# Ones-tile warm-up of eleven products, reordered last head-pair handover and shorter closing steps in an eight-core graph-attention layer

## Chip, cores and metric

One Trainium2 chip, all 8 cores, one launch. Each core computes 256 of the 2048 output rows and nothing is exchanged between cores. The metric is the device time in microseconds of the slowest core; the runs of the kernel before give a median of 399.3 us (399.29 to 399.51, three runs).

## What is computed

```python
q = (x @ Wq).reshape(h, n, d); k = (x @ Wk).reshape(h, n, d); v = (x @ Wv).reshape(h, n, d)
a = einsum('hnd,hmd->hnm', q, k) * d ** -0.5 + adj + adj
mask = adj == 0
a = where(mask, 0, softmax(where(mask, -1e6, a)))
out = einsum('hnm,hmd->hnd', a, v).transpose(1, 0, 2).reshape(n, h * d) @ Wout
return layernorm(x + out)
```

Here n = 2048, d = 256, h = 8, all in fp32; `x` is 2048 x 256, `adj` is 2048 x 2048. The reshapes mix rows and columns: a head holds 256 rows of `x` in 8 column blocks, which is why weights appear as 8 blocks of 256.

## The kernel before, in words

**Tiling.** The 8 heads are taken in 4 pairs. A pair has 4 steps, a step has 2 of the 8 blocks of keys, so there are 16 steps (0 to 15; steps 12 to 15 are the last pair). fp32 accuracy comes from operands split into a high part (ScalarE, a copy that rounds) and a low part (VectorE or GpSimd, the difference), and three products for each tile: low x high, high x low, high x high (`product`, lines 582 to 584). An item of the schedule is a name and its indices:

- `q` queries, `g` queries times a block of Wk, `s` scores, `t` probabilities times x, `o` (`weigh`) the result times a block of Wv into `ot_acc`. `ot_acc` holds O^T of a pair in two parts, m = 0 and 1.
- `cut` (line 874, VectorE) subtracts each query's maximum from the scores, in place; `exp` (line 536, ScalarE) exponentiates; `hi` (line 544, ScalarE) and `lo` (line 879, VectorE in the last pair) split the probabilities into `pt`. Each step has four such chunks, c = 0 to 3.
- `ot` splits a finished part of O^T: high on ScalarE (line 572), low on VectorE (line 896). `start` (line 718) runs the output products of part 0, `out` (line 727) those of part 1; VectorE divides and adds them to `y` (line 908).
- `sum` (line 463) adds the exponentials and `sumfold` (line 468) folds them, both on GpSimd; `sums` transposes the folded sums on TensorE (line 751) and reduces them on VectorE (line 884); `denom` (lines 889 to 892) forms the reciprocals.

**What sets the order.** `schedule()` writes out one list, `ITEMS`. Every engine walks that same list in order and does its own share of each item, with semaphores between the engines. So the place of an item in the list is its place in the queues of ScalarE, VectorE, GpSimd and TensorE at once. The banks of the PSUM `ring` (5) and the counts on semaphores are numbered from the list. SyncE issues the loads, each in list order of `LOADS`.

**The start.** GpSimd writes an identity matrix `ident` (lines 429 to 431) and a small tile of ones (line 433); TensorE waits for both and multiplies `ident` by itself five times (line 758), each an fp32 product that the profile shows as two rows. Then come the first queries, unsplit fp32 (`first_query`, line 605): `("q", 0, 0)` needs the first 512 KB block that SyncE loads (`first[0]`: two operands of 256 KB), `("q", 0, 1)` the second one (`first[1]`). Each has 4 products, 8 rows. ScalarE's first split (line 526) also reads the second block.

**The handover to the last pair.** After the scores of step 15, TensorE finishes O^T of pair 2 (`o` of step 11), `start` and `out` of pair 2, and then `t` of step 12. Meanwhile VectorE and ScalarE prepare the chunks of step 12 (`cut`, `exp`, `hi`, `lo`) and split O^T of pair 2, in the order of the list.

**The end.** After step 15's `o`, the two parts of O^T of pair 3 are split, the output products run, and for each half of the rows VectorE adds (line 908), forms mean and variance (lines 915 and 916), adds epsilon (line 917), ScalarE takes the root (line 575), VectorE inverts and scales (lines 955 and 956), SyncE stores.

Of the kernel before, what the change touches and what calls it, by code (L numbers as in the profile page):

```python
# [13 lines left out]
P = 128  # L14
# [22 lines left out]
WARM_UP = 5  # L37
# [85 lines left out]
def schedule():  # L123

    items = prologue()
    for s in range(GROUPS, STEPS):
# [32 lines left out]
        if u < GROUPS - 1:  # L159
            items += halves(t + 1, 0, 1, 2, 3) + o  # L160
            if u < GROUPS - 2:
                items += [("cut", t + 2, c) for c in range(4)]
            if p == 1:
                items += splits(("wv", 2 * u + 2), ("wv", 2 * u + 3))
                if u == 1:
                    items += splits(("wout", 0))
        elif s < STEPS - 1:
            items += [("fold", p, BOTH)] + splits(("xt", 2 * p + 2), ("xt", 2 * p + 3))
            items += o[:3] + [("ot", p - 1, 0), ("top", p, BOTH), o[3], ("ot", p - 1, 1)]
        else:  # L170
            items += [("top", p, BOTH), ("denom", p - 1)] + o[:2] + [("shift", p, BOTH), ("cut", t + 1, 0), o[2],
                                                                     ("ot", p - 1, 0), ("exp", t + 1, 0),
                                                                     ("cut", t + 1, 1), o[3], ("ot", p - 1, 1)]
# [4 lines left out]
    items += [("exp", t, 1), ("start", last - 1), ("cut", t, 2), ("hi", t, 0), ("lo", t, 0), ("hi", t, 1), outs[last - 1][0]]  # L178
    items += [("lo", t, 1), ("cut", t, 3), ("exp", t, 2), ("exp", t, 3)] + outs[last - 1][1:] + halves(t, 2, 3)
    for t in range(last * GROUPS, STEPS):  # L180
        o = weighings(t)
        a = transfers(t, 0) + transfers(t, 1)
        if t > last * GROUPS:
            a = [a[0], a[2], a[1], a[3]]
        if t == last * GROUPS:
            items += [("arg", last)]
            for c in range(4):
                items += [a[c], ("cut", t + 1, c)] + ([("exp", t + 1, c - 1)] if c else [])
            items += [("exp", t + 1, 3)] + halves(t + 1, 0, 1, 2, 3)
            items += splits(("wout", 2 * last), ("wout", 2 * last + 1)) + sums_of(t) + o  # L190
            items += [("cut", t + 2, c) for c in range(4)]
        elif t < STEPS - 1:
            items += [a[0], ("exp", t + 1, 0), a[1], ("exp", t + 1, 1), a[2], ("exp", t + 1, 2), ("hi", t + 1, 0), a[3]]
            items += [("lo", t + 1, 0), ("exp", t + 1, 3)] + halves(t + 1, 1, 2, 3) + sums_of(t) + o
            if t < STEPS - 2:
                items += [("cut", t + 2, c) for c in range(4)]
        else:
            items += sums_of(t) + a + o[:3] + [("ot", last, 0), o[3], ("sumfold", last), ("sums", last), ("denom", last),
                                               ("start", last), ("ot", last, 1)]
# [9 lines left out]
CHAINS = [x[1:] for x in ITEMS if x[0] == "top"]  # L209
LOWS_ON = ["dve" if s == 0 or s >= (PAIRS - 1) * GROUPS else "pool" for s in range(STEPS)]  # L210
# [15 lines left out]
def build(nc, first, operands, x_res, adj, out):  # L226
# [3 lines left out]
    with ExitStack() as ctx:  # L230
# [26 lines left out]
        ident = sb("ident", [P, P])  # L257
        unmasked = sb("unmasked", [P, 4])
# [13 lines left out]
        var_eps = sb("var_eps", [P, TILES])  # L272
# [16 lines left out]
        bias_ready = sem("bias_ready")  # L289
        ident_ready = sem("ident_ready")  # L290
# [137 lines left out]
        def _(pool):  # L428
# [65 lines left out]
            for x in ITEMS:  # L494
# [6 lines left out]
                elif x[0] == "sum":  # L501
                    sum_exponentials(x)
                elif x[0] == "sumfold":
                    fold_sums(x)
                elif x[0] == "floor":
                    find_floor()
                elif x[0] == "arg":
                    masked_argument(x[1])
# [3 lines left out]
        def _(act):  # L512
# [41 lines left out]
            for x in ITEMS:  # L554
# [14 lines left out]
                elif x[0] == "ot":  # L569
                    p, m = x[1:]  # L570
                    act.wait_ge(ot_full, p * KC + m + 1)
                    nc.scalar.activation(ot_of(0, m), ot_acc[:, m, :], ACT.Copy).then_inc(ot_hi_ready, 1)
            for i in range(TILES):
                act.wait_ge(var_ready, i + 1)
                nc.scalar.activation(std[:, i:i + 1], var_eps[:, i:i + 1], ACT.Sqrt).then_inc(std_ready, 1)
# [3 lines left out]
        def _(pe):  # L579
# [156 lines left out]
            def count_masked(k):  # L736

                pe.wait_ge(mask_ready, k + 1)
# [15 lines left out]
            pe.wait_ge(ident_ready, 1)  # L754
            pe.wait_ge(pool_step, 2)

            for _ in range(WARM_UP):
                nc.tensor.matmul(ring[:, RING - 1, 0:P], ident[:, :], ident[:, :], start=True, stop=True)
# [36 lines left out]
        def _(dve):  # L795
            steps_done = [0]
# [102 lines left out]

            def add_output(x):  # L900
# [11 lines left out]
            def variance(x):  # L912
# [3 lines left out]
                settled(nc.vector.bn_aggr(moments[:, i, :], stats[:, i, :]))  # L916
                nc.vector.tensor_scalar(var_eps[:, i:i + 1], moments[:, i, 1:2], EPS, None, ALU.add
                                        ).then_inc(var_ready, 1)

            for x in ITEMS:  # L920
# [18 lines left out]
                elif x[0] == "lo" and LOWS_ON[x[1]] == "dve":  # L939
                    lo_probability(*x[1:])  # L940
                elif x[0] == "sums":
# [10 lines left out]
            for i in range(TILES):  # L952
                one = slice(i, i + 1)
                dve.wait_ge(std_ready, i + 1)
                settled(nc.vector.reciprocal(inv_std[:, one], std[:, one]))
                nc.vector.tensor_scalar(y[:, i, :], y[:, i, :], moments[:, i, 0:1], inv_std[:, one],
# [35 lines left out]
```

## Time and profile before

| | us |
|---|---|
| median of the runs | 399.3 |
| the profiled execution, its own time | 399.05 |
| span of its slowest core, first to last instruction | 397.3 |
| spans of all eight cores | 394.4 to 397.3 |
| TensorE busy in the span | 386.1 (97%) |
| VectorE, ScalarE, GpSimd busy | 268.5, 178.3, 199.8 |
| mean granted clock of TensorE, as a share of full | 0.998 to 0.999 |

The time of an execution is its slowest core's span and some 1.75 us around it. A row of a timeline gives the start, the length, the engine (PE is TensorE, DVE VectorE, ACT ScalarE, POOL GpSimd), the line of the kernel, the operation, what it writes and reads, how many instructions were merged, and in brackets how long the engine had been idle before it and what ended that. Matmuls overlap: a 512-column product lasts 0.39 us and the next one starts 0.23 us after it.

### The profile page before, as it was taken

To read this page: it belongs to the slowest core of one execution; us is meant where nothing else is said; L and a number is where in the kernel's file an instruction comes from. 1 tells how busy PE (TensorE), PEld (TensorE's weight loads), DVE (VectorE), ACT (ScalarE), POOL (GpSimd) and SP (SyncE) were. 2 spreads that over 40 slices of the span, in tenths; PEclk is the share of its full clock that TensorE was granted. 3 is DMA by queue.
4 is the path that set the end of the run, shared out by engine and by line. 5 is a ranking of instruction groups with operands and counts; after the bars stand their busy time and mean duration, and the time that the engine had idled before them with its cause. 6 is when DMAs were issued, how large, how long until landed. Compare 5 with 4: busy or idle time off the path is not lost.

```text
span 397.3 us, 4839 instructions; the slowest of 8 cores (394.4 to 397.3 us)
## 1 busy us (share of the span) xinstructions
PE 386.1 (97%) x1786; PEld 319.0 (80%) x1786; DVE 268.5 (68%) x395; ACT 178.3 (45%) x324; POOL 199.8 (50%) x135
## 2 busy tenths in 40 slices
PE   6999999999999999999999999999999999999993
PEld 5888887888888888888888888888888888778883
DVE  0687798955756487864857467785685658986536
ACT  2643316836163424734435233772616231775532
POOL 0394413693869621883654820678190941034380
PEclk9999999999999999999999999999999999999999
DMA  7932002120110221100000011020000001000000
GB/s 175 301 107 79 2 1 79 55 53 2 30 50 2 53 54 54 26 27 2 0 2 0 0 47 61 27 54 0 0 2 1 0 8 47 2 0 0 2 0 26
DMA packets 7638, 14.19 MB, mean 36 GB/s; under 512 B 832, under 2 KB 1344, under 8 KB 7616
## 3 DMA queue, kind: packets, MB, share of 16 engines
q1 hardware_dynamic: 7616, 13.90, 12.5%
q8 instruction: 14, 0.23, 0.2%
q14 instruction: 8, 0.07, 0.1%
HBM read 13.63 MB, written 0.26 MB: 35 GB/s over the span
## 4 chain that ended last, share of the span: by engine, by line
PE 92%; DVE 5%; DMA 1%; ACT 1%; issue 0%; POOL 0%; DVEq 0%
PE ring L582 23%; PE ring L584 22%; PE ring L583 22%; PE ot_acc L582 7%; PE ot_acc L584 7%; PE ot_acc L583 7%; PE ring L605 2%; DMA scores<-first 1%; PE ring L751 1%; DVE y L908 1%; DVE running_max L842 1%; DVE scores L835 1%; DVE tt L813 0%; DVE scores L874 0%; PE shift_row L751 0%
## 5 line engine op out<-in xcount | busy, mean ns | idle before, releaser
L475 POOL TENSOR_TENSOR pt<-scores,pt 128x512 fp32r<-128x512 f32 x44 | 70.4, 1632 | 55.7 <-ACT pt L544 55.7
L813 DVE SCALAR_TENSOR_TENSOR tt<-ring,tt 128x512 fp32r<-128x512 f32 x72 | 49.6, 689 | 36.2 <-ACT tt L531 36.0
L813 DVE SCALAR_TENSOR_TENSOR gt<-ring,gt 128x512 fp32r<-128x512 f32 x56 | 38.3, 690 | 49.6 <-ACT gt L531 49.5
L531 ACT ACTIVATE gt<-ring 128x512 fp32r<-128x512 f32 x56 | 33.2, 596 | 83.8 <-PE ring L584 83.7
L531 ACT ACTIVATE tt<-ring 128x512 fp32r<-128x512 f32 x72 | 42.7, 598 | 59.7 <-PE ring L584 59.6
L463 POOL TENSOR_TENSOR running_sum<-running_sum,scores 128x1024 f32<-128x1024 f32 x24 | 57.6, 2399 | 12.0 <-DVE pt L879 11.0
L835 DVE TENSOR_TENSOR scores<-ring,bias 128x512 f32<-128x512 f32 x64 | 43.3, 689 | 14.1 <-PE ring L584 12.3
L582 PE MATMUL ot_acc<-tt,wv_split 128*128 128x512 f32 x128 | 50.4, 393 | 0.6 <-DVE tt L813 0.6
L582 PE MATMUL ring<-pt,xr 128*128 128x512 f32 x128 | 50.0, 391 | 0.3 <-DVE pt L879 0.3
L582 PE MATMUL ring<-qt,wk_split 128*128 128x512 f32 (+1 forms) x128 | 50.0, 391 | 0.2 <-POOL wk_split L442 0.2
L584 PE MATMUL ot_acc<-tt,wv_split 128*128 128x512 f32 x128 | 49.9, 390 | 0.0
L583 PE MATMUL ot_acc<-tt,wv_split 128*128 128x512 f32 x128 | 49.9, 390 | 0.0
L584 PE MATMUL ring<-pt,xr 128*128 128x512 f32 x128 | 49.8, 389 | 0.0
L583 PE MATMUL ring<-pt,xr 128*128 128x512 f32 x128 | 49.8, 389 | 0.0
L584 PE MATMUL ring<-qt,wk_split 128*128 128x512 f32 (+1 forms) x128 | 49.4, 386 | 0.0
L583 PE MATMUL ring<-qt,wk_split 128*128 128x512 f32 (+1 forms) x128 | 49.4, 386 | 0.0
L582 PE MATMUL ring<-gt,xt 128*128 128x512 f32 x112 | 43.9, 392 | 0.0
L584 PE MATMUL ring<-gt,xt 128*128 128x512 f32 x112 | 43.6, 389 | 0.0
L583 PE MATMUL ring<-gt,xt 128*128 128x512 f32 x112 | 43.6, 389 | 0.0
L874 DVE TENSOR_TENSOR scores<-scores,shift_row 128x512 f32<-128x512 f32 x64 | 41.3, 679 | 1.9 <-PE shift_row L751 1.6
L536 ACT ACTIVATE scores<-scores 128x512 f32<-128x512 f32 x64 | 37.5, 625 | 9.5 <-DVE scores L874 9.4
L842 DVE TENSOR_TENSOR running_max<-running_max,scores 128x1024 f32<-128x1024 f32 x24 | 40.2, 1674 | 0.8
(127 smaller groups left out, 622.6 us busy)
## 6 DMA issues: line engine op xcount, KB each, us to landing
raw<-operands SPq DMA_DIRECT2D x28, 256.0 KB, 2.7
scores<-operands SPq DMA_DIRECT2D x11, 256.0 KB, 8.5
bias<-adj SPq DMA_DIRECT2D x8, 256.0 KB, 10.2
scores<-first SPq DMA_DIRECT2D x2, 512.0 KB, 5.9
y<-x_res SPq DMA_DIRECT2D x1, 256.0 KB, 2.9
out<-y SPq DMA_DIRECT2D x2, 128.0 KB, 1.7
```

The costliest lines, as they stand in the source:

```text
L463: nc.gpsimd.tensor_tensor(running_sum[:, :, :, :], slots_of(s, 0) if first else running_sum[:, :, :, :], slots_of(s, kt), ALU.add).then_in ...
L475: nc.gpsimd.tensor_tensor(pt[:, c, 1, :], scores[:, chunk_slot(s, c), :], pt[:, c, 0, :].bitcast(F32), ALU.subtract).then_inc(pt_ready["po ...
L531: nc.scalar.activation(dst[0], src, ACT.Copy, scale=factor).then_inc(hi_ready, 1)
L536: nc.scalar.activation(scores[:, k, :], scores[:, k, :], ACT.Exp, scale=2.0).then_inc(exp_ready, 1)
L582: nc.tensor.matmul(dst, lhs(1), rhs(0), start=first, stop=False)
L583: nc.tensor.matmul(dst, lhs(0), rhs(1), start=False, stop=False)
L584: return nc.tensor.matmul(dst, lhs(0), rhs(0), start=False, stop=last)
L605: last = nc.tensor.matmul(two(bank_of(x))[:, m, :], two(raw_of(LOAD_NO["wq", 0]))[:, kc, m * P:(m + 1) * P], two(raw_of(LOAD_NO["xt", h])) ...
L813: nc.vector.scalar_tensor_tensor(out=dst[1], in0=src, scalar=factor, in1=dst[0].bitcast(F32), op0=ALU.mult, op1=ALU.subtract).then_inc(ban ...
L835: nc.vector.tensor_tensor(scores[:, n, :], bank_of(x), bias[:, k, :], ALU.add).then_inc(bank_free, 1)
L842: settled(nc.vector.tensor_tensor(running_max[:, hs, :, :], slots_of(s, 0)[:, hs] if first else running_max[:, hs, :, :], slots_of(s, kt)[ ...
L874: nc.vector.tensor_tensor(two(scores[:, k, :]), two(scores[:, k, :]), row, ALU.subtract).then_inc(shifted, 1)
```

## The change

The warm-up gets eleven products on a tile of ones, which VectorE writes (part of `running_max`, unused until the first maximum), and TensorE waits for that tile alone; its wait for GpSimd's tiles moves to the first item that needs them, the count of masked entries. In the handover all `cut` of step 12 come ahead of the `ot` that they stood behind, and `exp`, `hi`, `out` are interleaved anew. At the end, the last of the sums and the fold are done by VectorE, their transposes and the reduction come ahead of the fourth `o`, and the reciprocals ahead of the second `ot`. The addition of epsilon becomes the bias of ScalarE's root, with one tile that VectorE fills at the start, and the wait behind `bn_aggr` goes.

```diff
-WARM_UP = 5
+WARM_UP = 11
@@ schedule(), step 15
-            items += [("top", p, BOTH), ("denom", p - 1)] + o[:2] + [("shift", p, BOTH), ("cut", t + 1, 0), o[2],
-                                                                     ("ot", p - 1, 0), ("exp", t + 1, 0),
-                                                                     ("cut", t + 1, 1), o[3], ("ot", p - 1, 1)]
+            items += [("top", p, BOTH), ("denom", p - 1)] + o[:2] + [("shift", p, BOTH)] + cuts(t + 1, 0)
+            items += [("cut", t + 1, 1), o[2], ("cut", t + 1, 2), ("ot", p - 1, 0), ("exp", t + 1, 1), o[3],
+                      ("cut", t + 1, 3), ("ot", p - 1, 1)]
...
-    items += [("exp", t, 1), ("start", last - 1), ("cut", t, 2), ("hi", t, 0), ("lo", t, 0), ("hi", t, 1), outs[last - 1][0]]
-    items += [("lo", t, 1), ("cut", t, 3), ("exp", t, 2), ("exp", t, 3)] + outs[last - 1][1:] + halves(t, 2, 3)
+    items += [("start", last - 1), ("hi", t, 0), ("lo", t, 0), ("hi", t, 1), outs[last - 1][0], ("lo", t, 1), ("exp", t, 2)]
+    items += [("hi", t, 2), ("exp", t, 3), outs[last - 1][1], ("lo", t, 2)] + outs[last - 1][2:] + halves(t, 3)
@@ schedule(), last step
-            items += sums_of(t) + a + o[:3] + [("ot", last, 0), o[3], ("sumfold", last), ("sums", last), ("denom", last),
-                                               ("start", last), ("ot", last, 1)]
+            items += sums_of(t) + a + [("sumfold", last)] + o[:3] + [("sums", last), ("ot", last, 0), ("denom", last),
+                                                                     o[3], ("start", last), ("ot", last, 1)]
...
+DVE_SUM = ("sum", STEPS - 1, KC - 1)
...
+        spin = running_max[:, 0, 0, 0:P]
...
-        var_eps = sb("var_eps", [P, TILES])
+        eps = sb("eps", [P, 1])
@@ gpsimd
-                elif x[0] == "sum":
+                elif x[0] == "sum" and x != DVE_SUM:
                     sum_exponentials(x)
-                elif x[0] == "sumfold":
+                elif x[0] == "sumfold" and x[1] < PAIRS - 1:
                     fold_sums(x)
@@ scalar
+            act.wait_ge(eps_ready, 1)
             for i in range(TILES):
                 act.wait_ge(var_ready, i + 1)
-                nc.scalar.activation(std[:, i:i + 1], var_eps[:, i:i + 1], ACT.Sqrt).then_inc(std_ready, 1)
+                nc.scalar.activation(std[:, i:i + 1], moments[:, i, 1:2], ACT.Sqrt, bias=eps[:, 0:1]
+                                     ).then_inc(std_ready, 1)
@@ tensor
             def count_masked(k):
+                if k == 0:
+                    pe.wait_ge(ident_ready, 1)
+                    pe.wait_ge(pool_step, 2)
...
-            pe.wait_ge(ident_ready, 1)
-            pe.wait_ge(pool_step, 2)
+            pe.wait_ge(spin_ready, 1)
             for _ in range(WARM_UP):
-                nc.tensor.matmul(ring[:, RING - 1, 0:P], ident[:, :], ident[:, :], start=True, stop=True)
+                nc.tensor.matmul(ring[:, RING - 1, 0:P], spin[:, :], spin[:, :], start=True, stop=True)
@@ vector
+            nc.vector.memset(spin[:, :], 1.0).then_inc(spin_ready, 1)
+            nc.vector.memset(eps[:, :], EPS).then_inc(eps_ready, 1)
...
+            def last_sums():
+                dve.wait_ge(pool_summed, SUM_NO[DVE_SUM])
+                settled(nc.vector.tensor_tensor(running_sum[:, :, :, :], running_sum[:, :, :, :],
+                                                slots_of(*DVE_SUM[1:]), ALU.add))
+                nc.vector.tensor_tensor(running_sum[:, :, 0, :], running_sum[:, :, 0, :], running_sum[:, :, 1, :],
+                                        ALU.add).then_inc(sums_ready, 1)
...
                 settled(nc.vector.bn_stats(stats[:, i, :], y[:, i, :]))
-                settled(nc.vector.bn_aggr(moments[:, i, :], stats[:, i, :]))
-                nc.vector.tensor_scalar(var_eps[:, i:i + 1], moments[:, i, 1:2], EPS, None, ALU.add
-                                        ).then_inc(var_ready, 1)
+                nc.vector.bn_aggr(moments[:, i, :], stats[:, i, :]).then_inc(var_ready, 1)
...
+                elif x[0] == "sumfold" and x[1] == PAIRS - 1:
+                    last_sums()
```

## Rows read from the trace of the kernel before

**Rows 1.** The page, part 4: shares by engine of the chain that ended last.
```profile
PE 92%; DVE 5%; DMA 1%; ACT 1%; issue 0%; POOL 0%; DVEq 0%
```

**Rows 2.** Waits of TensorE, core 1: line, releaser, total us, times, longest.
```profile
PE ring L582 <- DVE tt L896: 0.6, 1, 0.6
...
PE ring L582 <- DVE pt L879: 0.3, 1, 0.3
```

**Rows 3.** Spans and granted clocks by core: the slowest, the fastest, and core 7.
```profile
core 1: 397.3 us, clock 0.999
...
core 6: 394.4 us, clock 0.998
core 7: 396.0 us, clock 0.998
```

**Rows 4.** Timeline of TensorE, 0 to 12 us: warm-up of core 1; first queries, cores 1, 6, 7.
```profile
1.65 2.47 PE L758 MATMUL ring<-ident 128*128 128x128 f32 x10 [1.65 <-POOL ones L433]
5.84 6.09 PE L605 MATMUL ring<-scores 128*128 128x256 f32 x16 [1.72 <-DMA scores<-first]
...
4.26 5.03 PE L605 MATMUL ring<-scores 128*128 128x256 f32 x16
...
5.54 5.20 PE L605 MATMUL ring<-scores 128*128 128x256 f32 x16 [1.42 <-DMA scores<-first]
```

**Rows 5.** Timeline of TensorE, core 1: windows 6.83 to 10.66 and 10.95 to 11.55 us.
```profile
6.40 4.46 PE L605 MATMUL ring<-scores 128*128 128x256 f32 x10
...
10.67 1.05 PE L605 MATMUL ring<-scores 128*128 128x256 f32 x4
```

**Rows 6.** Timeline: GpSimd's identity tile; ScalarE's first split, core 1, then core 7.
```profile
0.72 0.20 POOL L429 MEMSET ident<- 128x128 f32 x1 [0.29 <-POOLq L985]
...
7.94 0.63 ACT L526 ACTIVATE wk_split<-scores 128x512 fp32r<-128x512 f32 x1 [5.92 <-DMA scores<-first]
...
8.12 0.63 ACT L526 ACTIVATE wk_split<-scores 128x512 fp32r<-128x512 f32 x1 [6.11 <-DMA scores<-first]
```

**Rows 7.** Timeline of core 1, 343 to 349 us: VectorE, ScalarE, TensorE at the handover.
```profile
344.43 1.29 DVE L879 TENSOR_TENSOR pt<-scores,pt 128x512 fp32r<-128x512 f32 x2
...
343.24 0.63 ACT L536 ACTIVATE scores<-scores 128x512 f32<-128x512 f32 x1 [1.38 <-DVE scores L874]
...
345.27 0.47 PE L582 MATMUL ring<-pt,xr 128*128 128x512 f32 x1 [0.28 <-DVE pt L879]
...
348.85 0.50 PE L582 MATMUL ot_acc<-tt,wv_split 128*128 128x512 f32 x1 [0.62 <-DVE tt L813]
```

**Rows 8.** Timeline of core 1, 375 to 393 us: the end, in order of time.
```profile
375.05 9.83 POOL L463 TENSOR_TENSOR running_sum<-running_sum,scores 128x1024 f32<-128x1024 f32 x4 [6.00 <-DVE pt L879]
...
382.50 0.69 DVE L813 SCALAR_TENSOR_TENSOR tt<-ring,tt 128x512 fp32r<-128x512 f32 x1 [0.67 <-ACT tt L531]
...
387.11 0.60 PE L751 MATMUL ring<-ident,running_sum 128*128 128x128 f32 x4
387.31 0.60 ACT L572 ACTIVATE tt<-ot_acc 128x512 fp32r<-128x512 f32 x1 [0.77 <-PE ot_acc L584]
...
387.47 0.36 PE L582 MATMUL ring<-wout_split,tt 128*128 128x256 f32 x1
...
387.75 0.69 DVE L884 TENSOR_REDUCE exp_sum<-ring 128x4 f32<-128x512 f32 x1 [0.48 <-PE ring L751]
...
388.96 0.69 DVE L896 SCALAR_TENSOR_TENSOR tt<-ot_acc,tt 128x512 fp32r<-128x512 f32 x1
...
389.79 0.35 PE L582 MATMUL ring<-wout_split,tt 128*128 128x256 f32 x1 [0.65 <-DVE tt L896]
...
392.14 0.15 DVE L917 TENSOR_SCALAR var_eps<-moments 128x1 f32<-128x1 f32 x1
392.21 1.00 DVE L908 SCALAR_TENSOR_TENSOR y<-ring,inv_denom,y 128x256 f32<-128x256 f32 x2
```

**Rows 9.** VectorE's additions of the size of a sum (line 842, all in the span): ns minimum/median/maximum.
```profile
L842 DVE TENSOR_TENSOR running_max<-running_max,scores x24: 1224/1688/2144, 38.5 to 330.2; 128x1024 f32<-128x1024 f32 x24
```

More of the change, by code:

```diff
@@ L289, in build @@
         bias_ready = sem("bias_ready")
+        spin_ready = sem("spin_ready")
+        eps_ready = sem("eps_ready")
         ident_ready = sem("ident_ready")
@@ L952, in _ @@
             for i in range(TILES):
-                one = slice(i, i + 1)
                 dve.wait_ge(std_ready, i + 1)
-                settled(nc.vector.reciprocal(inv_std[:, one], std[:, one]))
-                nc.vector.tensor_scalar(y[:, i, :], y[:, i, :], moments[:, i, 0:1], inv_std[:, one],
+                settled(nc.vector.reciprocal(inv_std[:, i:i + 1], std[:, i:i + 1]))
+                nc.vector.tensor_scalar(y[:, i, :], y[:, i, :], moments[:, i, 0:1], inv_std[:, i:i + 1],
                                         ALU.subtract, ALU.mult).then_inc(out_ready, 1)
```

## The prediction

> **What bounds the kernel now.** I read the chain of waits first: 92% of it is TensorE [rows 1]. So a saving elsewhere counts only where TensorE, or what follows its last product, waits for it. TensorE's list of waits then shows where: after the first 20 us only three of any size are left, 0.6 us before the last output products and 0.6 and 0.3 us at the handover to the last head pair (the first and the last stand in [rows 2]). The rest of the loss lies at the two ends.
>
> The start is read from the cores beside each other. Spans run from 394.4 to 397.3 us at the same granted clock [rows 3]. The first queries end at 11.93 us on core 1, at 9.29 on core 6, at 10.74 on core 7 (start and length of the sixteen rows) [rows 4]. Span less that end is 385.4, 385.1 and 385.3 us. So everything behind the first queries takes the same time on these cores, and the slowest core is simply the one whose first queries end last: a microsecond won there is a microsecond of the result, until something else in the start is later.
>
> Why do they end so late? On core 1 ten rows in a row took 4.27 us to the next start, 0.43 each; the last four start about 0.22 apart [rows 5]. The granted clock is written as full throughout, but a factor of two between equal products is that of TensorE's two levels, 1.2 and 2.4 GHz, so I go by the spacing. Core 6 needs 5.03 us for the same sixteen rows, core 1 6.09. With the first start 0.56 us ahead of the second and a tail of 0.38 us on the last row, about 10 of core 1's later gaps are slow and about 5 of core 6's: the rate doubled some 4.9 us after the first row on core 1 and 2.7 us on core 6. The ten warm-up rows from 1.65 us on did not bring it about, and on core 1 TensorE then idled 1.72 us for the data [rows 4].
>
> **The change, part by part.** The sum is made against the profiled execution: span 397.3, own time 399.05, 1.75 around it; the median is 0.25 above it.
>
> *Warm-up.* The wait for GpSimd's identity goes. VectorE has no work before ScalarE's first split ends, past 8 us; its write of the ones has no row, and I take GpSimd's write of a tile of that size, 0.20 us from 0.72 on [rows 6], bounds 0.1 and 0.5. With a hand-over of 0.1 TensorE starts at 1.04 instead of 1.65. Twenty-two rows instead of ten add 12 x 0.214 (half a slow 256-column row), so the last slow row ends at 1.04 + 2.47 + 12 x 0.214 = 6.1, and the next product may follow at about 5.9. TensorE then works from 1.04 until the first block, 5.84 on core 1. Counting as for the first queries, the rate doubles 2.7 to 4.9 us after 1.04, at 3.7 to 5.9, before the first queries. Two cores are few; I allow up to 7.5.
>
> All sixteen rows fast take 0.13 (the first) + 15 x 0.216 + 0.38 = 3.75 us, from 5.88 to 9.63. But the second eight rows also need the second block. ScalarE's first split marks its arrival: 7.94 on core 1, 8.12 on core 7 [rows 6]. From there 0.13 + 7 x 0.216 + 0.38 = 2.02, so the ends are 9.96 on core 1 and 10.14 on core 7. A doubling at 7.5 gives 10.4 at most. With each core's constant the slowest span is 395.4, against 397.3: **1.9 us less**. Bounds: nothing, if the products on ones do not raise the rate; 2.3, if the second block is not what binds (9.63 + 385.4). The later loads are a cover: core 6 has shown the constant with an end at 9.29. TensorE's wait for GpSimd's tiles moves to the count behind the scores of step 0, long after both exist: nothing. The tile of epsilon costs VectorE a small write before its first work: nothing.
>
> *Handover.* TensorE stops twice, and the stops cost more than the idle time shown: a 512-column product lasts 0.39 us but the next starts 0.23 later (six take 1.37 us, the distance of the two copies of O^T parts [rows 8]), so each stop also loses 0.16, and its first product is 0.08 or 0.11 longer. That makes 0.28 + 0.16 + 0.08 = 0.52 and 0.62 + 0.16 + 0.11 = 0.89 [rows 7]. Both are VectorE's doing: the last two `lo` run from 344.43 to 345.72, and ScalarE had idled 1.38 us for the last subtraction. Now two subtractions, 0.60 us apart each as in the pair of `lo`, leave the queue behind the second `ot` and run while VectorE waited for the copies of O^T. That is 1.2 us; I take 1.0, since the additions of the output parts, which now stand sooner, wait for TensorE. The first stop goes. The second is set by VectorE's unbroken queue behind the last `lo`, which is 1.0 earlier while TensorE arrives 0.5 earlier: some 0.3 to 0.4 of it stays, and ScalarE's exponential ahead of the third `t` copy is late next. TensorE's product of 348.85 starts **1.0 us earlier**. Bounds: 1.4, both stops gone; and a loss of 0.6, if ScalarE's first `exp`, now ahead of the first O^T copy, is late for it by its whole length of 0.63. I take the value near the rows.
>
> *Last sums.* GpSimd's four sums take 9.83 us from 375.05 on, so three end at 382.42. VectorE finishes its last `lo` of step 15 at 383.19 [rows 8] and then waits for nothing. The sum's price on VectorE lies between 1.22 and 2.14 us, by additions of that size [rows 9]; GpSimd has nothing more to do then, so I take 1.24. The fold, 128x512, adds 0.69 like the other VectorE operations of that size [rows 8], and handing over 0.1: ready at 385.2. TensorE reaches the transposes one `o` sooner than before, at 387.11 - 1.37 = 385.74: no wait; at 2.14 us it waits 0.4. The Trainium skill (SBUF — State Buffer, "Who interferes with whom") states that a VectorE instruction with two SBUF inputs contends with a GpSimd instruction that reads SBUF; by that rule the low price holds behind GpSimd's last sum, and were the two to overlap, the sum would take the high price and the transposes would wait.
>
> The transposes cost TensorE 0.36 (387.11 to the first output product at 387.47), now ahead of the fourth `o`: the second O^T copy starts at 387.67 instead of 387.31 [rows 8]. Queued on VectorE behind the reduction (386.4 to 387.1): the first part's difference (to 387.8), the reciprocals (to 388.3), the second part's difference, which with the copy's end of 388.27 runs 388.31 to 389.0 instead of 388.96 to 389.65. TensorE now waits a little for the first part (387.8), its twelve products take 1.43, and the last output products start at 389.3 instead of 389.79: 0.5 less, and 0.05 more because they come without a stop.
>
> *Closing steps.* Without epsilon's addition on VectorE each half loses 0.07 (392.14 to 392.21) and VectorE's wait for the aggregation's end, which I put at 0.14, about the length of so short an instruction [rows 8]: 0.21 twice, on the path both times. ScalarE's root with a bias costs as before. End together **0.95 us less**; bounds 0.0 (the reorder costs what the steps bring) and 1.1.
>
> Sum: 1.9 + 1.0 + 0.95 = 3.85, so 395.2 against 399.05. The median lies 0.25 above that execution; with part of that I forecast **395.3**.
>
> **The rivals.** (a) *The ones do not warm.* TensorE starts the first queries slow, as behind the identity. For it: ten warm-up rows changed nothing on any core shown. Against: the rate doubled on each core shown behind ordinary fp32 products, and these are of the same kind, with no pause for data behind them. Then the latest core stays at 11.9 and only the end gains: 399.3 - 1.95 = 397.3. (b) *The end gives nothing*: a new wait on VectorE or ScalarE, whose order is changed at both places, takes back the handover's 1.0 and the reorder's 0.5; the start and 0.4 of the steps stay: 399.3 - 2.3 = 397.0. (c) *Slower*: the rate stays low past the first queries into the groups behind them, because the long warm-up puts off the rise. Each microsecond at the lower rate costs half a microsecond. Core 1 doubled at 10.7; to eat the end's 1.95 and another 0.8 the doubling must come after 10.7 + 2 x 2.75 = 16.2 us. At 17.0 the time would be 399.3 - 1.95 + 3.15 = 400.5. Against it: all cores shown had doubled within 5 us of the first query.
>
> **How the numbers follow.** The forecast has 0.72, (a) 0.13, (b) 0.10, (c) 0.02; 0.03 is for a mixture that ends near the old time. What a measurement can tell from no change here is 0.2%, 0.8 us. The range ends at all parts' upper bounds, 399.05 - 2.3 - 1.4 - 1.1 = 394.3, and at (a), 397.3, which takes in (b). Faster: 0.95 without a reserve; I keep 0.94, and 0.03 each for the other two.
>
> **What the profile would show.** Right: the second half of the sixteen query rows 0.22 apart on every core, the slowest ending near 10.1; spans of the cores within 1 us; the stop before step 12's second head gone; the first output addition at the end some 0.55 earlier against the last `o`, and no instruction between aggregation and root. Wrong: rows 0.43 apart beyond 8 us, TensorE idle before the transposes of the sums, or a stop longer than 0.6 before step 12's `o`.

## The result, and the profile after

The changed kernel takes **396.03 us** (median of six runs), the kernel before 399.36 beside it: 3.3 us less, a ratio of 0.9923 [0.9909, 0.9938]. The forecast was 395.3, the range 394.3 to 397.3. The profiled execution takes 395.9 against 399.05, its slowest core's span 394.1 against 397.3. In 53 of the 57 executions of the eight experiments below that take the start part alone or vary the changed kernel with its eleven warm-up products, two to eight cores had a granted clock of 0.81 from about 10 to 170 us and the whole took 415 to 418 us (once 424), which none of the changed kernel's eleven executions showed and the kernel before showed once (417.96); what brings it stays open (a warm-up on zeros or on the identity had it on a chip on which the ones did not), so these kernels are read on their cores at full clock.

To say where the time went I cut a core's span at two places: where its first queries end (as in [rows 4]), and where VectorE's last instruction ends. The stretch between them, **the middle**, hardly depends on the core: 383.02 to 383.18 us on the eight cores before, 381.40 to 381.53 after.

| us | before, core 1 (slowest) | after, core 4 (slowest) | difference |
|---|---|---|---|
| first queries end | 11.93 | 10.16 | -1.77 |
| the middle | 383.18 | 381.45 | -1.73 |
| from VectorE's end to the span's end (the store) | 2.19 | 2.49 | +0.30 |
| span | 397.3 | 394.1 | -3.2 |

Core 1 before had the longest middle; against the usual 383.08 the gain there is 1.6.

The chain's shares after (the page, part 4) have no DMA left, where [rows 1] had 1%: on the slowest core the first queries no longer wait idle for their first block.

```profile
PE 93%; DVE 4%; ACT 1%; issue 0%; POOL 0%; DVEq 0%; ACTq 0%
```

Spans and granted clocks after, the fastest core and the slowest; the spread is 1.5 us, where [rows 3] had 2.9:

```profile
core 1: 392.6 us, clock 0.996
...
core 4: 394.1 us, clock 0.998
```

Waits of TensorE after, core 4 (line, releaser, total us, times, longest). Of the stops of [rows 2] only 0.2 us at the handover is left; the first line is the start, until the ones are written.

```profile
PE ring L765 <- DVE running_max L803: 1.0, 1, 1.0
PE ring L588 <- POOL wk_split L446: 0.2, 1, 0.2
PE ot_acc L588 <- DVE tt L822: 0.2, 1, 0.2
PE ring L760 <- DVE running_max L857: 0.2, 1, 0.2
```

**The start.** TensorE's timeline, 0 to 13 us, core 1 and then core 4:

```profile
1.04 4.16 PE L765 MATMUL ring<-running_max 128*128 128x128 f32 x22 [1.04 <-DVE running_max L803]
5.03 3.98 PE L611 MATMUL ring<-scores 128*128 128x256 f32 x16
...
1.04 5.06 PE L765 MATMUL ring<-running_max 128*128 128x128 f32 x22 [1.04 <-DVE running_max L803]
5.89 4.27 PE L611 MATMUL ring<-scores 128*128 128x256 f32 x16
```

Twenty-two rows at the spacing of [rows 4] would take 2.47 + 12 x 0.214 = 5.04 us. On core 1 they take 4.16: the distance between rows falls from 0.21 to 0.11 inside the warm-up. It does so on five cores (0, 1, 2, 3, 6), between 4.1 and 5.7 us; core 5 shows no slow query rows either. On cores 4 and 7 the warm-up stays slow; on core 4 the first four query rows are 0.43 apart and the rate rises at about 7.4, on core 7 only the first row is slow and it rises at about 6.7. The sixteen query rows, 6.09 us on core 1 before, take 3.6 to 4.5, waits for the second block included. What ends last differs: core 4's second block lands at 6.54 (ScalarE's first split), and the late rise sets its end of 10.16. Core 7 starts at 6.22, when its first block is there; its ninth row, the first that needs the second block, starts at 8.27, 0.22 behind the eighth, so that block (8.09) is just in time, and the late start and one slow row set the end, also 10.16. On cores 0, 1 and 2 TensorE does stop for the second block, longest on core 2, which ends at 10.08 (core 7, then core 2):

```profile
6.22 3.94 PE L611 MATMUL ring<-scores 128*128 128x256 f32 x16
...
5.57 1.97 PE L611 MATMUL ring<-scores 128*128 128x256 f32 x8
8.11 1.97 PE L611 MATMUL ring<-scores 128*128 128x256 f32 x8 [0.58 <-DMA scores<-first]
```

**The handover**, timeline of core 4, 340 to 347 us, by engine (VectorE, ScalarE, then VectorE's difference and the product that wait for it):

```profile
340.71 0.68 DVE L888 TENSOR_TENSOR pt<-scores,pt 128x512 fp32r<-128x512 f32 x1
342.23 0.68 DVE L888 TENSOR_TENSOR pt<-scores,pt 128x512 fp32r<-128x512 f32 x1
...
344.14 0.63 ACT L540 ACTIVATE scores<-scores 128x512 f32<-128x512 f32 x1 [0.40 <-DVE scores L883]
344.67 0.58 ACT L535 ACTIVATE tt<-ring 128x512 fp32r<-128x512 f32 x1
...
345.29 0.69 DVE L822 SCALAR_TENSOR_TENSOR tt<-ring,tt 128x512 fp32r<-128x512 f32 x1
...
346.04 0.50 PE L588 MATMUL ot_acc<-tt,wv_split 128*128 128x512 f32 x1 [0.21 <-DVE tt L822]
```

The last `lo` ends at 342.91 instead of 345.72. The product of 348.85 in [rows 7] stands at 346.04, and its stop is 0.21 instead of 0.62; measured from the end of the first queries it is 1.04 earlier (0.94 against a core with the usual middle). What it waits for can be followed upwards in these lines: VectorE's difference (345.29) waits for ScalarE's copy (344.67), the copy stands behind an exponential (344.14), and that one waited 0.40 for a subtraction. VectorE's own queue is close behind: its subtraction ahead of the difference (344.62, 0.67 long) ends at 345.29 as well.

**The end**, timeline of core 4 from 372 us on, to be read against [rows 8]:

```profile
372.20 7.36 POOL L467 TENSOR_TENSOR running_sum<-running_sum,scores 128x1024 f32<-128x1024 f32 x3 [6.00 <-DVE pt L888]
...
380.25 1.21 DVE L911 TENSOR_TENSOR running_sum<-running_sum,scores 128x1024 f32<-128x1024 f32 x1
...
381.50 0.69 DVE L913 TENSOR_TENSOR running_sum<-running_sum 128x512 f32<-128x512 f32 x1
...
382.90 0.60 PE L760 MATMUL ring<-ident,running_sum 128*128 128x128 f32 x4
...
386.47 0.35 PE L588 MATMUL ring<-wout_split,tt 128*128 128x256 f32 x1
...
388.60 0.18 DVE L932 BATCH_NORM_AGGREGATE moments<-stats 128x2 f32<-128x6 f32 x1
388.70 0.97 DVE L924 SCALAR_TENSOR_TENSOR y<-ring,inv_denom,y 128x256 f32<-128x256 f32 x2
388.86 1.28 ACT L580 ACT_TABLE_LOAD   x1 [3.33 <-DVE moments L932]
390.15 0.52 ACT L580 ACTIVATE std<-moments,eps 128x1 f32<-128x1 f32 x2
390.16 0.18 DVE L932 BATCH_NORM_AGGREGATE moments<-stats 128x2 f32<-128x6 f32 x1
390.48 0.16 DVE L970 RECIPROCAL inv_std<-std 128x1 f32<-128x1 f32 x1
```

The folded sums are ready at 382.2, before TensorE comes for them at 382.90, and the last output products (386.47) have no stop. Counted from the first queries' end they stand 1.55 earlier than in [rows 8], 0.5 more than the handover gave. By the additions behind the first half (388.70 against 392.21) it is 1.74, as one closing step fewer would make it. Then nothing more is won: the first inversion, too, stands 1.74 earlier and not 1.95. The new thing in these lines is ScalarE's **table load**, 1.28 us. Before it ran behind the last O^T copy, under the output products:

```profile
387.93 1.28 ACT L575 ACT_TABLE_LOAD   x1
```

Now it starts at 388.86, when the first half's mean and variance are done, ends at 390.14, and both roots run back to back behind it. A root with the bias takes 0.29 us (0.52 for the two, which overlap), one without it took 0.20 before.

### The profile page after: what moved, and what is told of

It reads as the page before. It is cut to its first block, busy times and chain, and to the rows that moved or that the text cites. A ratio compares the mean times of both kernels' runs of the same rounds, so it can differ in the third digit from the quotient of the medians.

```text
span 394.1 us, 4862 instructions; the slowest of 8 cores (392.6 to 394.1 us)
## 1 busy us (share of the span) xinstructions
PE 386.4 (98%) x1798; PEld 320.2 (81%) x1798; DVE 270.2 (69%) x397; ACT 178.5 (45%) x324; POOL 196.0 (50%) x133
## 4 chain that ended last, share of the span: by engine, by line
PE 93%; DVE 4%; ACT 1%; issue 0%; POOL 0%; DVEq 0%; ACTq 0%
PE ring L588 23%; PE ring L590 22%; PE ring L589 22%; PE ot_acc L588 7%; PE ot_acc L590 7%; PE ot_acc L589 7%; PE ring L765 1%; PE ring L611 1%; PE ring L760 1%; DVE running_max L851 1%; DVE y L924 1%; DVE scores L844 1%; DVE pt L888 0%; DVE tt L822 0%; DVE scores L883 0%; PE shift_row L760 0%
## 5 line engine op out<-in xcount | busy, mean ns | idle before, releaser
L467 POOL TENSOR_TENSOR running_sum<-running_sum,scores 128x1024 f32<-128x1024 f32 x23 | 55.2, 2399 | 11.9 <-DVE pt L888 10.9
```

The lines of the kernel that those rows point to most:

```text
L467: nc.gpsimd.tensor_tensor(running_sum[:, :, :, :], slots_of(s, 0) if first else running_sum[:, :, :, :], slots_of(s, kt), ALU.add).then_in ...
```

## The experiments

The theory: three parts act in three places and add up, 1.8 at the start, 0.95 at the handover, 0.7 at the end, where 0.24 is lost to the table load. The rivals: the start is won by something other than the warm-up's length (the content of the tile, the earlier first product); the end gives nothing and all is the handover's; the load has nothing to do with the closing steps. "Ends" are those of the first queries, the lowest and the highest of the cores.

| kernel | us | ends | the middle |
|---|---|---|---|
| before | 399.1 to 399.4 | 9.29 to 11.93 | 383.02 to 383.18 |
| the change | 396.03 | 9.01 to 10.16 | 381.40 to 381.53 |
| start only | 417.4 | 8.78 to 10.06 | 383.00 to 383.14 |
| start only, again | 417.45 | 9.19 to 10.61 | 383.02 to 383.16 |
| handover only | 398.36 | to 12.57 | 382.08 to 382.19 |
| end only | 398.61 | to 12.62 | 382.37 to 382.46 |
| change, epsilon's wait at the start | 416.32 | to 9.91 | 381.19; 382.59 to 382.67 |
| change, epsilon's wait at the O^T copy | 415.53 | to 9.99 | 381.23, 381.25 |
| change, last sum on GpSimd | 416.6 | to 10.41 | 382.21 to 382.25 |
| change, two more reorderings | 415.62 | to 10.37 | 381.11, 381.08 |
| the change, other chip | 395.9 | 8.88 to 10.53 | 381.46 to 381.53 |
| change, warm-up on zeros | 415.13 | 9.09 to 10.31 | 381.41 to 381.52 |
| change, warm-up on the identity | 415.94 | 9.23 to 10.47 | 381.45 to 381.50 |
| two more reorderings, start of before | 397.72 | to 12.46 | 381.02 to 381.12 |

### The three parts, each alone

The start: the warm-up's lines of the change put into the kernel before.

```diff
-WARM_UP = 5
+WARM_UP = 11
...
+        spin = running_max[:, 0, 0, 0:P]
...
+            nc.vector.memset(spin[:, :], 1.0).then_inc(spin_ready, 1)
...
```

> The kernel before with the warm-up part alone. Theory (the three parts lie in different places of TensorE's queue and add): 1.7 to 1.9 us less than before, ratio about 0.9955, first queries ending at 10.2 us at most, span less that end unchanged at 385.1 to 385.4 us, the late stops at the handover and the end as before. Rival (the gain at the start is taken back by a later load or split): the end of the first queries moves but span less that end grows, ratio above 0.998.

Ends of 8.78 to 10.06 and a middle as before, with TensorE's stops of 0.6 and 0.3 in place: the start acts at the start alone. Its shortest execution took 397.43, 1.7 below the 399.11 of the kernel before; there is only this one near that time. The same kernel on another chip:

> The kernel before with the warm-up part alone, once more, since the first try ran almost wholly with a granted clock of 0.92 on four cores. Theory: 1.7 to 1.9 us less than before where the clock is full on all cores, ratio about 0.9955; from the end of the first queries to VectorE's last instruction 383.0 to 383.2 us, as before. Rival (the warm-up itself brings the lower clock, on any chip): four cores again at 0.92 and some 417 us.

Ends of 9.19 to 10.61 and the middle unchanged again; the time of the whole is the rival's, 417.45.

The handover: only its two hunks in the order of the items.

```diff
-                ... [("shift", p, BOTH), ("cut", t + 1, 0), o[2], ("ot", p - 1, 0), ("exp", t + 1, 0), ("cut", t + 1, 1), ...
+            items += ... [("shift", p, BOTH)] + cuts(t + 1, 0)
+            items += [("cut", t + 1, 1), o[2], ("cut", t + 1, 2), ("ot", p - 1, 0), ("exp", t + 1, 1), o[3], ...
...
```

> The kernel before with the new order of the handover alone. Theory: the first of the two stops goes, the second shrinks from 0.62 to about 0.2 us idle; span less the end of the first queries 384.2 to 384.5 us, 0.9 to 1.0 us less in time, ratio about 0.9976. Rival (the queue of VectorE only moves the wait to a later step): a new wait of TensorE behind step 12, ratio 0.999 to 1.000. The end of the first queries varies from run to run by some tenths and blurs the ratio; the difference within the span is the measure.

398.36 against 399.11, 0.9978 [0.9969, 0.9987]. The middle is 0.94 shorter. TensorE's waits on core 6 (same columns as above) keep the stop of the end, have 0.2 at the handover, and the stop for `pt` is gone:

```profile
PE ring L582 <- DVE tt L896: 0.7, 1, 0.7
...
PE ot_acc L582 <- DVE tt L813: 0.2, 1, 0.2
```

The end: its order of items, VectorE's last sum, epsilon as the bias.

```diff
-            items += sums_of(t) + a + o[:3] + [("ot", last, 0), o[3], ("sumfold", last), ("sums", last), ...
+            items += sums_of(t) + a + [("sumfold", last)] + o[:3] + [("sums", last), ("ot", last, 0), ("denom", last), o[3], ...
...
+            act.wait_ge(eps_ready, 1)
...
+                nc.scalar.activation(std[:, i:i + 1], moments[:, i, 1:2], ACT.Sqrt, bias=eps[:, 0:1]
...
```

> The kernel before with the new closing part alone (sum and fold on VectorE, reciprocals ahead, epsilon as a bias). Theory: last output products 0.5 us earlier against the last transfers, closing steps 0.2 us shorter instead of the 0.42 forecast, since ScalarE's table load now waits for the first variance; 0.7 us less in all, ratio about 0.998. Rival (the missing part of the gain at the end is a longer store and not the table load): the table load starts right behind the last O^T copy and the time from the last VectorE instruction to the end of the span is 0.3 us longer than the 2.1 to 2.2 us of before.

398.61, 0.9989 [0.9981, 0.9998]. The middle is 0.68 shorter, the handover's stops stay, and the store takes 2.11 to 2.18, so the closing lines don't lengthen it. The late load is there as well, on a kernel with the old start and the old handover (timeline of core 5):

```profile
392.28 1.28 ACT L580 ACT_TABLE_LOAD   x1 [3.33 <-DVE moments L930]
```

0.94 and 0.68 make 1.62; the changed kernel's middle is 1.60 shorter. The parts add up, and the rival by which the end gives nothing falls.

### The table load

In ScalarE's program of the changed kernel the automatic load stands behind one of two waits that follow each other (the load's own wait is in the rows; that the other one stayed with the root is inferred):

```
before:  ACT_TABLE_LOAD                   ACTIVATE std<-var_eps     [waits var_ready]
after:   ACT_TABLE_LOAD [waits var_ready]  ACTIVATE std<-moments,eps [waits eps_ready]
```

Both waits precede the root. One went to the root, the other, the late one, to the load. First trial: the wait for epsilon moved to the head of ScalarE's program, which leaves the root one wait.

```diff
         def _(act):
+            act.wait_ge(eps_ready, 1)
             def split_load(n):
...
-            act.wait_ge(eps_ready, 1)
             for i in range(TILES):
```

> The changed kernel with ScalarE's wait for the epsilon tile moved from ahead of the first root to the start of ScalarE's program. Theory (two waits in a row ahead of the first root hold the automatic table load behind them): the table load starts within 0.1 us of the end of the last O^T copy, the first inversion follows the second aggregation by 0.1 us instead of 0.3, and the time is 0.2 to 0.25 us below the changed kernel, 395.75 to 395.85. Rival (the load is tied to the root itself, or VectorE is busy then anyway): load still late or no difference in time.

Half of it held. At the end the load ran early again, and core 0's middle was 381.19. On cores 1, 6 and 7 it was 382.59 to 382.67: the same thing had happened at the start. There the first activation now had two waits ahead of it, and the first table load took the one for the data; TensorE waits 1.4 us for what follows. On core 0 the data was there at 6.36, and the late load was hidden. ScalarE's timeline, core 1:

```profile
7.71 1.28 ACT L531 ACT_TABLE_LOAD   x1 [7.71 <-DMA scores<-first]
9.00 0.63 ACT L531 ACTIVATE wk_split<-scores 128x512 fp32r<-128x512 f32 x1
```

The miss confirms the mechanism at a second place. Second trial: the wait placed ahead of the first copy of O^T, that of the first head pair (not of the last, as the expectation says), which needs no new table.

```diff
+                    if p == m == 0:
+                        act.wait_ge(eps_ready, 1)
                     act.wait_ge(ot_full, p * KC + m + 1)
...
-            act.wait_ge(eps_ready, 1)
             for i in range(TILES):
```

> The changed kernel with ScalarE's wait for the epsilon tile moved to its first copy of the last O^T part, which needs no new table. Theory: the table load is free of waits again, at the start as well as at the end; it starts within 0.1 us of the end of the last O^T copy, and from the first queries' end to VectorE's last instruction 381.2 us instead of 381.48, as core 0 showed in the first try; 0.25 to 0.3 us less time than the changed kernel. Rival (a wait of TensorE behind the first queries stays, as on three cores of the first try): 382.6 us there.

The middle is 381.23 and 381.25 on the two cores at full clock, **0.24 below the change**, with no new wait of TensorE. Timeline of core 2: the load runs behind the last O^T copy, the roots are no longer back to back, and the first inversion follows the second aggregation, ahead of it on VectorE, by 0.10 instead of 0.32.

```profile
383.80 0.60 ACT L578 ACTIVATE tt<-ot_acc 128x512 fp32r<-128x512 f32 x1 [1.22 <-PE ot_acc L591]
384.42 1.28 ACT L581 ACT_TABLE_LOAD   x1
387.68 0.29 ACT L581 ACTIVATE std<-moments,eps 128x1 f32<-128x1 f32 x1 [1.99 <-DVE moments L933]
...
389.03 0.18 DVE L933 BATCH_NORM_AGGREGATE moments<-stats 128x2 f32<-128x6 f32 x1
389.13 0.13 DVE L971 RECIPROCAL inv_std<-std 128x1 f32<-128x1 f32 x1
```

The Trainium skill (ScalarE: Activation LUTs, "What ACT_TABLE_LOAD costs") gives 1283 ns for a load; every load in these traces took 1.28 us. The cost here was not its length but where it stood.

### The last sum back on GpSimd

```diff
-                elif x[0] == "sum" and x != DVE_SUM:
+                elif x[0] == "sum":
                     sum_exponentials(x)
-                elif x[0] == "sumfold" and x[1] < PAIRS - 1:
+                elif x[0] == "sumfold":
                     fold_sums(x)
```

> The changed kernel with the last sum and the fold back on GpSimd, everything else as changed. Theory (the transposes now stand one o earlier in TensorE's queue, so the sums must be ready earlier too): GpSimd's four sums and fold end 0.5 to 0.6 us after TensorE reaches the transposes, TensorE idles that long there, and the time is 0.5 us above the changed kernel, ratio to before about 0.9935. Rival (the move to VectorE only frees GpSimd): no idle time ahead of the transposes and no difference.

The middle grows by 0.74, somewhat more than expected. GpSimd's fourth sum ends at 381.51, its fold at 382.88, and TensorE stands 0.52 us before the transposes (timeline of core 0):

```profile
371.69 9.82 POOL L467 TENSOR_TENSOR running_sum<-running_sum,scores 128x1024 f32<-128x1024 f32 x4 [5.99 <-DVE pt L888]
381.60 1.28 POOL L472 TENSOR_TENSOR running_sum<-running_sum 128x512 f32<-128x512 f32 x1
...
383.07 0.63 PE L760 MATMUL ring<-ident,running_sum 128*128 128x128 f32 x4 [0.52 <-POOLq L475]
```

So the earlier place of the transposes depends on VectorE's sum (1.21 us there).

### Warm-up: the content or the count

The change again on another chip, with zeros instead of ones, and with eleven products on the identity, which start at 1.65 behind GpSimd as before:

```diff
-            nc.vector.memset(spin[:, :], 1.0).then_inc(spin_ready, 1)
+            nc.vector.memset(spin[:, :], 0.0).then_inc(spin_ready, 1)
...
-                nc.tensor.matmul(ring[:, RING - 1, 0:P], spin[:, :], spin[:, :], start=True, stop=True)
+                nc.tensor.matmul(ring[:, RING - 1, 0:P], ident[:, :], ident[:, :], start=True, stop=True)
```

> The changed kernel itself, on whichever chip this is. Theory (the warm-up lets all eight cores reach the full rate together, within about 3 us, and some cores' granted clock is then lowered to 0.81): on a chip that does so, two to six cores at a mean of 0.92 to 0.93, 416 to 418 us, the others at spans of 392.6 to 394.6. Rival (it was the kernels of the other experiments, not the warm-up): 396.0 us, all cores at full clock.

> The changed kernel with the warm-up tile filled with zeros in place of ones; the products of the warm-up have no use, so the output is the same. On the rate: theory (any products raise it) the rate doubles at 4 to 7.5 us after the span's start as with the ones, first queries end at 9 to 10.2; rival (the content matters) the rate doubles only 2.7 to 5 us after the first query, whose ends lie at 9.5 to 12. On the lower clock: if it comes from the early common rise of the rate, it comes here as well (416 to 418 us); if from the products on ones, it does not (396 us).

> The changed kernel with its eleven warm-up products on the identity matrix again, behind the wait for GpSimd (1.65 us instead of 1.04); handover and end as changed. Theory (count and absence of a pause do it, not the tile): the warm-up ends near 6.7 us where the rate has not risen, the rate doubles at 4.5 to 8 us, first queries end at 9.5 to 10.7, 0.3 to 0.5 us later than with the ones, 396.4 us at full clock. Rival (ones are needed): first queries end at 12 or later, 398 us or more. On the lower clock as for the zeros.

The change: 395.9, 0.9918 [0.9905, 0.9931], the rival's time. Zeros: the ends are 9.09 to 10.31, the twenty-two rows take 4.11 to 5.06 us, so the rate rises inside the warm-up on zeros too; three of its seven executions took 395.75 to 396.15, which gives 0.9916 [0.9901, 0.9931]. The eleven products on the identity do the same (timeline of TensorE, core 1):

```profile
1.65 4.13 PE L764 MATMUL ring<-ident 128*128 128x128 f32 x22 [1.65 <-POOL ones L437]
5.61 3.62 PE L611 MATMUL ring<-scores 128*128 128x256 f32 x16
```

Ends of 9.23 to 10.47 and a middle of 381.45 to 381.50. Expected were ends 0.3 to 0.5 later than with the ones, whose latest are 10.16 and 10.53; 10.47 lies between. So eleven products rather than five make the difference; neither the ones nor the 0.6 us of earlier start can be seen in the ends. Five products on ones were not tried. Eleven products also leave hardly a pause ahead of the first queries (0.5 us at most in the changed kernel's profile, 1.72 on core 1 before). The pause alone is not the reason: on core 6 before, the first queries followed the five products at 4.26 without one and still took 5.03 us. How far the pause adds to it no run tells.

### Two more reorderings

On top of epsilon's wait at the O^T copy, step 12's copy that stood behind an exponential goes ahead of it, and at the end the first part of O^T goes ahead of the sums.

```diff
-            for c in range(4):
-                items += [a[c], ("cut", t + 1, c)] + ([("exp", t + 1, c - 1)] if c else [])
+            items += [a[0], a[1], ("cut", t + 1, 0), a[2], ("exp", t + 1, 0), ("cut", t + 1, 1), a[3], ("exp", t + 1, 1), ...
...
-            items += sums_of(t) + a + [("sumfold", last)] + o[:3] + [("sums", last), ("ot", last, 0), ("denom", last),
+            items += sums_of(t) + a + [("sumfold", last)] + o[:3] + [("ot", last, 0), ("sums", last), ("denom", last),
```

> The changed kernel with the early table load, with the first O^T difference ahead of the reduction of the sums at the end, and with the third t of step 12 ahead of the second subtraction. Theory: 0.25 to 0.3 from the table, 0.1 to 0.15 from the first swap (TensorE's stop of 0.15 ahead of its output products goes), 0.15 to 0.2 from the second (VectorE's queue ahead of step 12's o is one subtraction shorter); 381.48 becomes 380.9 to 381.0 us, ratio to before about 0.9908. Rival (each wait is followed by the next one close behind): 381.2 us, the table alone.

The middle is 381.08 and 381.11, 0.14 below the trial before and 0.1 short of what was expected. The handover's stop is gone from TensorE's waits and the product behind it stands 0.13 earlier, counted from the first queries' end, than in the changed kernel. The new order takes an exponential out of the copy's way and a subtraction out of VectorE's; which of the two gave how much is not shown. The swap at the end gave nothing: the first output products no longer stop, but the last ones now do. With the start of before the same kernel can be timed as a whole:

```diff
-WARM_UP = 11
+WARM_UP = 5
...
```

> The version of e8 (handover, end, early table load, both swaps) with the start of the kernel before: five products on the identity. Theory: full clock on all cores as in the kernel before, first queries as before, from their end to VectorE's last instruction 381.0 to 381.2 us; 1.9 to 2.0 us below the kernel before on the same chip, ratio about 0.9951. Rival (the reordering, not the warm-up, brings the lower clock): 416 us here too.

397.72, 0.9957 [0.9944, 0.9970]: the middle is 2.0 shorter, as expected, the whole 1.6 less than before, without any of the start's gain. No version here beat the changed kernel as a whole.

## Why the prediction held, and where it was off

**The start** was forecast at 1.9 and gave 1.77. The account held in the main: the rows come 0.22 apart by the second half on every core, and the rate rises at 4.1 to 7.4 us where up to 7.5 was allowed. That the slowest end is 10.16 where 10.14 was worked out is in part luck: the 10.14 was core 7's second block, and on core 7 the first block and one slow row set the end, on core 4 the late rise. The cover itself was named rightly; it binds on core 2 (10.08), and on the other chip on core 4, which waited 0.92 for it and ended at 10.53. Rivals (a) and (c) are refuted by the rows of the warm-up itself and by the ends.

**The handover**, forecast at 1.0, gave 0.94 alone and in the whole. The first stop went, a stop of 0.21 stayed at the second, and ScalarE's exponential ahead of the copy was late next, with VectorE's queue close behind; the new order gave 0.13 more.

**The end** is the term that was mis-sized: 0.95 forecast, 0.68 measured. Its reorder gave the 0.5, VectorE's sum took 1.21 us where 1.24 was taken, and TensorE did not wait for it; it waits 0.15 for the first part of O^T (384.88), as forecast. (The row of 382.50 that the prediction calls VectorE's last `lo` is its last difference of a `t` result; the time that it takes from it is right.) The low price also agrees with the rule of the Trainium skill (SBUF — State Buffer, "Who interferes with whom") that the prediction cites: GpSimd's last sum was over (379.56) when VectorE's began. No run here has VectorE's last sum beside one of GpSimd's, so the high price is not shown for it. The step that failed is the sentence "ScalarE's root with a bias costs as before". The root takes 0.29 us instead of 0.20, and, which weighs more, with a second wait ahead of it the table load stood behind the first half's statistics; together this took 0.24, about one of the two 0.21. Where the load runs early the longer root costs nothing that can be seen: the first inversion follows the second aggregation at once. With the load early the end gives about 0.9, that is, the closing steps give their 0.42 and nearly all of the forecast. Rival (b) is refuted by the parts alone.

**The sum.** Against 3.85 the profiled execution gained 3.15. Start 0.13, handover 0.06, end 0.27 less than forecast; the store on the slowest core 0.30 longer (2.09 to 2.49 on the cores after, 2.08 to 2.22 before); 0.05 more around the span; and 0.1 back, since core 1's middle before was longer than the others'. That is 0.71 of the 0.70. The store was in no term. It was 2.11 to 2.18 with the end's part alone, so the new closing lines are not it. It comes with the start: the start alone has 2.13 to 2.55 in its two profiles, and the four kernels with the start of before have 2.08 to 2.22 on all 32 cores. That eight cores now end closer together and store at the same time would fit, but no run tests it, and the cause stays open.

**The signs.** Spans within 1 us were forecast, 1.5 came. The first output addition was to stand 0.55 earlier against the last `o` and stands 0.94 earlier (from 386.88 to 390.42 before, from 384.50 to 387.10 after); 0.36 of that is the transposes, which now stand ahead of that `o` and which the sign left out. None of the signs of being wrong appeared.

## What to carry to other kernels

Cut each core's span at a marker of its own, here the end of the first queries: the stretch behind it repeated within 0.2 us where spans differed by 3, and parts of 0.1 us could be read on it. When a wait is added ahead of the first activation that needs another table, look at which instruction carries it in the trace, and give each such activation one wait only. Judge a warm-up by where equal rows come closer together and by what then ends last, the rate or the data: here the rate set the end on core 4 (10.16), the data on core 2 (10.08).

## What the runs showed of the hardware

The rate rose behind products on zeros as behind ones and the identity (22 rows in 4.11 to 5.06 us), so what the tile holds did not matter for the rate. The granted clock did not show that rise: it stood at full (1.00 on core 1 before, 6 to 12 us) while equal rows were 0.43 and 0.22 us apart. And an automatic table load can take over a wait that was written for the instruction behind it: 1.28 us of load then stood on the path at the end (0.24 lost) and, in one trial, at the start (1.4 lost).
